# Last three block read-backs one slot earlier, and GpSimd making both halves of fourteen raw arrays, in a four-layer cross-attention kernel

**Profile.** The page is one execution under the profiler, slowest core; times in us unless marked ns, Lnnn a source line. Parts: engine busy times, 40 slices in busy tenths (PEclk is TensorE's granted clock), DMA queues, the critical chain, the costliest instruction groups (busy, mean ns, idle before and its releaser), DMA issues.

```text
span 725.5 us, 22183 instructions
## 1 busy us (share of the span) xinstructions
PE 699.9 (96%) x7269; PEld 549.5 (76%) x7269; DVE 544.1 (75%) x2539; ACT 611.1 (84%) x2547; POOL 372.1 (51%) x443
## 2 busy tenths in 40 slices
PE   7889999999999999999999999999999999999995
PEld 6667777777777777887778787778787877777774
DVE  6566676676766766677898888899988998767673
ACT  4997887877988877787899999999999999777782
POOL 4663543433655423355566878866666654433331
PEclk9999999999999999999999999999999999999999
DMA  6395665655667555545777898877777787655543
GB/s 227 117 278 170 188 182 173 190 171 168 210 220 227 178 180 164 165 152 166 224 235 242 244 279 255 263 225 246 235 233 247 234 250 237 200 161 182 167 149 114
DMA packets 182785, 147.79 MB, mean 204 GB/s; under 512 B 13616, under 2 KB 145808, under 8 KB 182672
## 3 DMA queue, kind: packets, MB, share of 16 engines
q1 hardware_dynamic: 182016, 146.33, 65.4%
q10 hardware_dynamic: 656, 0.06, 0.1%
HBM read 79.22 MB, written 67.11 MB: 202 GB/s over the span
## 4 chain that ended last, share of the span: by engine, by line
PE 65%; DVE 14%; ACT 9%; issue 7%; DMA 2%; POOL 1%; SPq 1%; ACTq 0%
PE ps_p L555 12%; PE ps_p L556 11%; PE ps_p L557 11%; PE ps_o L714 10%; PE ps_s L664 9%; ACT probs L894 6%; PE ps_y L555 4%; DVE probs L1066 3%; DVE ps_s L1049 3%; PE ps_y L557 2%; PE ps_y L556 2%; DVE o_hl L1076 2%; DVE nmax L1049 1%; DMA probsT<-blocks 1%; PE ps_s L685 1%
## 5 line engine op out<-in xcount | busy, mean ns | idle before, releaser
L894 ACT ACTIVATE probs<-ps_s,nmax 128x128 f32<-128x128 f32 x1024 | 367.7, 394 | 92.7 <-DVE nmax L1049 86.0
L489 POOL TENSOR_TENSOR probs<-probs,rden 128x512 f32<-128x512 f32 x252 | 262.3, 1041 | 319.3 <-DVE rden L1060 317.9
L1049 DVE CUSTOM_DVE_ANT_0 ps_s<-ps_s,bias 128x128 f32<-128x128 f32 x768 | 199.6, 322 | 115.0 <-issue 114.4
L894 ACT ACTIVATION_READ_ACCUMULATOR probs<-ps_s,nmax 128x1 f32 x1024 | 237.7, 233 | 0.0
L1066 DVE STREAM_TRANSPOSE probs<-probs 128x512 f32<-128x512 f32 x252 | 173.9, 690 | 0.5 <-POOL probs L489 0.2
L664 PEld LDWEIGHTS ps_s<-k_sb,q_sb 64*64 64x64 f32 x3072 | 82.8, 132 | 34.8 <-ACT probs L894 22.9
L714 PE MATMUL ps_o<-probsT,v_sb 128*64 128x128 f32 x1504 | 102.8, 279 | 6.4 <-DMA probsT<-blocks 5.5
L1049 DVE DVE_READ_ACCUMULATOR2_ANT nmax<- 128x1 f32 x768 | 108.2, 141 | 0.0
L664 PE MATMUL ps_s<-k_sb,q_sb 64*64 64x128 f32 x3072 | 106.0, 275 | 2.1 <-ACT q_sb L830 1.0
L714 PEld LDWEIGHTS ps_o<-probsT,v_sb 128*64 128x64 f32 x1504 | 80.2, 136 | 23.2 <-issue 16.3
L1076 DVE TENSOR_TENSOR o_hl<-ps_o,o_hl 128x512 fp32r<-128x512 f32 x94 | 64.8, 690 | 21.6 <-ACT o_hl L868 21.5
(11 more groups left out here) (126 smaller groups left out, 1105.6 us busy)
## 6 DMA issues: line engine op xcount, KB each, us to landing
blocks<-probs SPq DMA_DIRECT2D x252, 256.0 KB, 2.7
probsT<-blocks SPq DMA_DIRECT2D x504, 128.0 KB, 2.9
raw<-in_raws SPq DMA_DIRECT2D x28, 256.0 KB, 3.9
raw<-in_raws SPq DMA_DIRECT2D x24, 192.0 KB, 3.5
xT<-in_x SPq DMA_DIRECT2D x4, 256.0 KB, 4.7
out_x<-xT SPq DMA_DIRECT2D x4, 256.0 KB, 3.7
v_sb<-in_rows ACTq DMA_DIRECT2D x1, 49.5 KB, 3.0
tok_i<-in_tokens ACTq DMA_DIRECT2D x1, 1.5 KB, 2.6
```

What stands on the lines that cost most here:

```text
L489: pool.tensor_tensor(p, p, rden[:, n % 4, :].unsqueeze(1).unsqueeze(3).to_broadcast([P, NB32, 4, BL]), ALU.mult).then_inc(norm_done, 1)
L894: last = act.activation(dst, src, ACT.Exp, scale=scale, bias=nmax[:, n % 4, j:j + 1], accum_out=den[:, n % 4, j:j + 1])
L1049: last = dve.tensor_tensor_reduce(sc, sc, bias[:, layer, :], 1.0, FAR, ALU.add, ALU.min, nmax[:, n % 4, j:j + 1])
```

**Old kernel.**

- time, median of 3 (range): 729.39 us (727.25 to 729.45)
- profiled execution, its own time: 727.32 us
- profiled execution, span: 725.5 us
- busy: TensorE matmul, weight load: 96%, 76%
- busy: VectorE, ScalarE, GpSimd: 75%, 84%, 51%
- chain that ended last: TensorE, VectorE, ScalarE, issue: 65%, 14%, 9%, 7%

**Computes.**

```python
# L0, L1, L3 (L2: x normalised first, grouped heads of 8, no column bias, no bo)
q = (x @ Wq).reshape(B, HW, 16, 64).transpose(0, 2, 1, 3)
k = (ctx @ Wk).reshape(B, T, 16, 64).transpose(0, 2, 1, 3)
v = (ctx @ Wv).reshape(B, T, 16, 64).transpose(0, 2, 1, 3)
logits = einsum('bhqd,bhkd->bhqk', q, k) * 64 ** -0.5 + col_bias   # bias at two token pairs
probs = softmax(logits)
out = einsum('bhqk,bhkd->bhqd', probs, v).transpose(0, 2, 1, 3).reshape(B, HW, 1024)
x = out @ Wo + bo + x
```

**Patch.** The read-backs of the last three pairs that go through DRAM (slots 246 to 251) are issued at the step of the store two slots after the pair's first, where they stood at the step of the one three slots after; `cross` of the pair (248, 249) so comes ahead of the store of slot 251 in the queue. For the raw arrays that fall between the second narrow group and the last one (slots 116 to 211, which are the arrays 38 to 51), GpSimd makes the upper half too, with a copy in front of its subtraction; it waits for the load and for the last readers of the replaced weights itself. `wait_replaceable` holds the waits that stood in ScalarE's `upper`.

```diff
+def whole_on_pool(j):
+    return AT["n", 1, 0, 0] <= RAW[j][0] < AT["n", NG - 1, 0, 0]
+
+def uppers(j, pool):
+    return sum(whole_on_pool(i) == pool for i in range(j))
...
+        def wait_replaceable(eng, j):
+            item = RAW[j][1:]
+            eng.wait_ge(raw_loaded[j % RAWS], 16 * (j // RAWS + 1))
+            if item[0] == "w" and item[1]:
+                wait_made(eng, "k", G * item[1] - 1, item[2])
+                wait_made(eng, "q", G * item[1] - 1, item[2])
+            elif item[0] == "v" and item[1]:
+                wait_made(eng, "v", G * item[1] - 1, GB * item[2] + GB - 1)
+            elif item[0] == "o" and item[1]:
+                eng.wait_ge(y_ready, Y_NTH["y", G * item[1] - 1, 4 * item[2] + 3] + 1)
...
@@ SyncE @@
-                if (n - TLAG - 1) % 2 == 1 and 2 < n - TLAG - 1 <= NS - ENDING + 1:
-                    cross((n - TLAG - 1) // 2 - 1)
+                m = n - TLAG - 1
+                if m % 2 == 1 and 2 < m < NS - ENDING - 4:
+                    cross(m // 2 - 1)
+                elif m % 2 == 0 and NS - ENDING - 4 <= m <= NS - ENDING:
+                    cross(m // 2 - 1)
...
@@ GpSimd @@
             def lower(j):
-                pool.wait_ge(raw_hi, j + 1)
                 item = RAW[j][1:]
+                if whole_on_pool(j):
+                    wait_replaceable(pool, j)
+                    pool.tensor_copy(raw_dst(item, 0), raw_src(j)).then_inc(raw_hi_pool, 1)
+                    pool.wait_ge(raw_hi_pool, uppers(j, True) + 1)
+                else:
+                    pool.wait_ge(raw_hi, uppers(j, False) + 1)
                 pool.tensor_tensor(raw_dst(item, 1), raw_src(j), raw_dst(item, 0).bitcast(F32), ALU.subtract)\
                     .then_inc(raw_lo_pool, 1)
...
@@ ScalarE: upper() calls wait_replaceable(act, j) in place of these waits @@
-                    if RAW[j][0] == n:
+                    if RAW[j][0] == n and not whole_on_pool(j):
                         upper(j)
...
@@ VectorE @@
-                dve.wait_ge(raw_hi, j + 1)
+                dve.wait_ge(raw_hi, uppers(j, False) + 1)
```

More of the change, by code:

```diff
@@ L310, in build_program @@
         raw_loaded = [sem(f"raw_loaded{i}") for i in range(RAWS)]
-        raw_hi, raw_lo, raw_lo_pool = sem("raw_hi"), sem("raw_lo"), sem("raw_lo_pool")
+        raw_hi, raw_hi_pool, raw_lo, raw_lo_pool = (sem("raw_hi"), sem("raw_hi_pool"), sem("raw_lo"),
+                                                    sem("raw_lo_pool"))
         x_loaded = [sem(f"x_loaded{g}") for g in range(G)]
@@ L793, in upper @@
                 item = RAW[j][1:]
[L794 to L801, removed]
+                wait_replaceable(act, j)
                 act.activation(raw_dst(item, 0), raw_src(j), ACT.Copy).then_inc(raw_hi, 1)
```

**Outcome.** The edit hardly moved the run time (+0.29%).

The changed kernel took 730.8 us (median of 20 executions, 728.5 to 733.9) against 728.85 us for the kernel before (median of 20, 726.8 to 731.8). The ratio is 1.0029, with a 95% interval of 1.0015 to 1.0043: slower, by about 2.1 us, where 725.3 us had been forecast.

The account below looks back on a forecast made before the run. The prediction took SyncE's queue order to decide the end, and ScalarE and TensorE to be near saturation in the mixed stretch. End, ScalarE relief and late normalisations: 729.4 - 2.2 - 2.7 + 0.8 = 725.3 us, range 722.3 to 728.8.

Parts of the forecast that it names:

- On average it fits: GpSimd in the mixed stretch: copies, up to 16 us in all, fit since it waits 70.9 us in 240 us for reciprocals.
- normalisations that come late where two arrays share a slot: Slots with two arrays: normalisation 2 to 3 us late, VectorE's transposes wait; gives back perhaps 0.8 us.
- The gain of 2.7 us from relieving ScalarE: Mixed stretch: fourteen upper halves, some 8.5 us, leave ScalarE; at most about 2.7 us are on the path, TensorE binds next.
- The end: Last slots: earlier read-back of slots 248 and 249 removes TensorE's 2.96 us idle; next read-back leaves about 2.2 us gain.
- The way to the other side: GpSimd delays transposes some 0.5 us at most of fourteen arrays; 7 us lost, 4.9 gained, 731.5 us; chance of slower 0.10.

**Why the prediction was wrong.**

**The main cause.** The changed kernel is slower, 730.8 us against 728.85, since the fourteen copies take up time in GpSimd's in-order queue, and five of them stand where that queue had none left. Unread copies put into the kernel before at the same fourteen places, with every upper half still made by ScalarE, made it take 1.0060 of the time before. With the five copies of slots 148 to 154 (2.9 us) back on ScalarE and all else as changed, the kernel took 0.9984 of the time before instead of 1.0029, some 3.3 us less.

**"On average it fits" was the step that failed.** The prediction took GpSimd's idle time over 240 us, 70.9 us, as room for the copies. Around slots 150 to 157 there was none: the kernel before ran GpSimd for 15.5 us without a wait, through four subtractions of raw arrays, three rounds of Newton steps and the normalisations, to the lower half that TensorE reads at 466.10 us. That was just in time. With four copies in between it came late, TensorE stood 2.2 us, and VectorE's waits for normalisations rose from 0.2 to 9.5 us. The Trainium skill ("PSUM — Partial Sum Buffer", "Engine vs sequencer instructions") says that the queues of ScalarE, VectorE and GpSimd are strict FIFO; the timelines agree, the lower half stands behind the copies and normalisations ahead of it in program order.

**The loss was mis-sized.** The prediction allowed 0.8 us for normalisations that come late where two arrays share a slot. With GpSimd's part of the change alone, the trace from slot 128 to slot 148 was 0.8 us longer than before, and from slot 148 to slot 171 it was 2.9 us longer, 3.7 us in all. The prediction looked at raw arrays alone and not at what else GpSimd does in these slots. That the first half took just the 0.8 us allowed is chance: they arise behind Newton steps too, those of slots 134 to 136.

**The gain of 2.7 us from relieving ScalarE did not show.** It was read from the softmax work of two windows, 356 records against 366, as if the difference were ScalarE's. The kernel with unread copies, which lacks the relief, took 1.0060 of the time before, and the one whose GpSimd makes the upper halves 1.0045; the intervals overlap, and in the traces all but 0.3 us of the difference is a fall of the clock. So where GpSimd comes late, no gain from a freer ScalarE is shown; what it would be worth with GpSimd free was not measured.

**The end came out as forecast.** The forecast was 2.2 us, given without a sum, from issuing the read-back of slots 248 and 249 ahead of the store of slot 251, with the next read-back as the next limit. With that order of the queue alone the ratio was 0.9971 (2.1 us), and TensorE's next wait, 1.5 us, is for that next read-back. Two things in it were not foreseen, so that the size came out this close is luck in part. Of the 2.96 us of idle time only about 2.0 were the read-back's, the rest is a wait for VectorE to read the output bank. And the clock, which fell to 0.50 behind the long wait, now stays up: 16 matmuls that took 1.51 us take 1.09.

**The sum.** In the traces GpSimd's part costs 0.8 + 2.9 = 3.7 us and the end gives back 2.1, so 1.6 us are left. A fall of TensorE's clock behind the new wait, worth about 1.3 us, adds to it in some executions. Measured were 2.1 us (1.1 to 3.1). The way to the other side that the prediction named, late normalisations that VectorE hands on, is of the kind that happened, at a chance of 0.10; it was too rare a chance for an engine whose local load had not been read. That its 731.5 us is near the measured time is luck in part: it had 7 us lost, alike at most of the arrays, and 4.9 gained, where the traces show 3.7, more than half of it at five arrays, and 2.1.

**What to carry to other kernels.**

Before moving work onto an engine that is idle on average, read its timeline at the very places where the work will stand: where its rows show no waits, added time comes out behind them, less the slack of whoever reads next. Work of several kinds that falls together makes such full places, here Newton steps and raw arrays. With the five arrays of the fullest place left on ScalarE the ratio was 0.9984, with all fourteen moved 1.0029; but with none moved, and only the read-backs issued earlier, it was 0.9971, so the move had nothing to gain that these runs could show. A transfer that waits behind another one's condition in the same issuing queue is worth reordering, and its gain is bounded by the next wait: here first VectorE's, then that of the next transfer.

**What was not expected of the hardware.**

GpSimd's plain copies were cheaper than ScalarE's of the same arrays in these traces: 0.51 us against 0.59 us for most of the weight arrays (medians 506 and 586 ns), and half its own subtraction's time (1.0 to 1.3 us), which reads two operands.

After one wait of TensorE of 2.2 us the granted clock was 0.55 to 0.60 in one execution, and 32 score matmuls took 1.99 us for 1.10; after the same wait of 2.23 us in another it stayed at 1.00. In a third execution the clock fell to 0.50 after waits of 0.7 and 0.4 us, at a place where two others kept it after waits as long. So a trace of one execution can show 1.0 to 1.3 us that the next does not have, and the stretch is to be compared with the clock beside it.
